# Two quantised FFNs around attention on eight cores: scales of h and z in one instruction pair, and z moved in the order of the engines

**Profiler page.** The page is one execution under the profiler, slowest core; times in us unless marked ns, Lnnn a source line. Parts: engine busy times, 40 slices in busy tenths (PEclk is TensorE's granted clock), DMA queues, the critical chain, the costliest instruction groups (busy, mean ns, idle before and its releaser), DMA issues. The chain is left out here.

```text
span 679.0 us, 9831 instructions; the slowest of 8 cores (676.9 to 679.0 us)
## 1 busy us (share of the span) xinstructions
PE 634.2 (93%) x3224; PEld 301.6 (44%) x3224; DVE 570.9 (84%) x1088; ACT 432.7 (64%) x815; POOL 150.1 (22%) x214
## 2 busy tenths in 40 slices
PE   0698999999889999999999999999999999997997
PEld 0565777777645432233333333322333323264775
DVE  6989978897459999999999999999999992888773
ACT  3554455675553677777777777777777777833332
POOL 4454354441134400000101000001001001135421
PEclk9999999999999999999999999999999999999899
DMA  8200000000046440300302103003000000000001
GB/s 230 83 2 5 0 1 0 1 1 0 1 126 166 120 82 1 71 9 1 71 9 54 26 1 72 9 2 71 9 1 10 2 1 8 1 1 0 1 16 47
DMA packets 17955, 22.30 MB, mean 33 GB/s; under 512 B 4080, under 2 KB 15088, under 8 KB 17648
## 3 DMA queue, kind: packets, MB, share of 16 engines
q1 hardware_dynamic: 17904, 21.67, 12.9%
HBM read 14.75 MB, written 5.77 MB: 30 GB/s over the span
## 5 line engine op out<-in xcount | busy, mean ns | idle before, releaser
L1552 DVE TENSOR_REDUCE row_max<-ps 128x1 f32<-128x512 f32 x512 | 323.5, 681 | 25.4 <-PE ps L1683 24.7
L1683 PE MATMUL ps<-K,Q 96*128 96x512 bf16 x512 | 191.6, 382 | 1.6 <-DVE qk_rest L1546 1.6
L1771 PE MATMUL ps<-Q,K 99*128 99x512 bf16 x512 | 170.0, 379 | 1.1 <-ACT y L1531 0.7
L1531 ACT ACTIVATE y<-ps 128x512 f32<-128x512 f32 x256 | 131.8, 602 | 37.4 <-PE ps L1771 37.0
L1531 ACT ACTIVATE yT<-ps 128x512 f32<-128x512 f32 x256 | 132.0, 602 | 36.7 <-PE ps L1771 35.4
L1110 PE MATMUL ps<-w_ffn,zT 128*128 128x352 f32 x384 | 118.2, 460 | 4.0 <-DVE h_f L988 2.5
L1683 PEld LDWEIGHTS ps<-K,Q 96*128 96x128 bf16 x512 | 49.4, 97 | 151.1 <-DVE row_max L1552 86.5
L1110 PEld LDWEIGHTS ps<-w_ffn,zT 128*128 128x128 f32 x384 | 71.1, 190 | 40.0 <-issue 2.9
L1771 PEld LDWEIGHTS ps<-Q,K 99*128 99x128 bf16 x512 | 49.5, 98 | 56.0 <-ACT y L1531 7.6
L1692 PE MATMUL ps<-yT,V 128*32 128x512 f32 x512 | 68.2, 605 | 0.5 <-ACT yT L1531 0.5
L1692 PE MATMUL ps<-y,V 128*32 128x512 f32 x512 | 68.2, 605 | 0.0
(11 more groups left out here) (136 smaller groups left out, 633.1 us busy)
## 6 DMA issues: line engine op xcount, KB each, us to landing
k_parts<-qk_part SPq DMA_DIRECT2D x24, 128.0 KB
K<-k_parts SPq DMA_DIRECT2D x7, 384.0 KB, 5.2
x_res<-in_x SPq DMA_DIRECT2D x2, 1024.0 KB, 11.4
K<-k_parts SPq DMA_DIRECT2D x7, 256.0 KB, 5.9
q_parts<-qk_part SPq DMA_DIRECT2D x12, 128.0 KB
Q<-q_parts SPq DMA_DIRECT2D x16, 96.0 KB, 2.2
Q<-q_parts SPq DMA_DIRECT2D x16, 64.0 KB, 2.0
Q<-neg_turned SPq DMA_DIRECT2D x64, 1.5 KB
```

The lines of the kernel that those rows point to most:

```text
L1531: nc.scalar.activation(probs[(DUO * n + c // 2) % PROBS][:, c % 2 * 512:(c % 2 + 1) * 512], ps_s[:, c], ACT.Exp, scale=float(DH) ** -0.5). ...
L1552: nc.vector.tensor_reduce(mx[:, r % SLOTS, kb, t:t + 1], ps_b[:, bank, :], AX.X, ALU.max).then_inc(bank_free, 1)
L1683: nc.tensor.matmul(ps_b[:, bank, :], Q[g % SLOTS][0:PRODUCTS, of * P:(of + 1) * P], K[g % SLOTS][0:PRODUCTS, at:at + 512], start=True, sto ...
L1771: nc.tensor.matmul(ps_s[:, c], K[g % SLOTS][:, e * S + kt * P:e * S + (kt + 1) * P], Q[g % SLOTS][:, at:at + 512], start=True, stop=True). ...
```

**Starting point.**

| what | value |
|---|---|
| time, median of 2 runs | 681.42 us (680.64 to 682.2) |
| profiled execution, its own time | 680.76 us |
| span of its slowest core | 679.0 us (the cores: 676.9 to 679.0) |
| busy: PE, DVE, ACT, POOL | 634.2, 570.9, 432.7, 150.1 us |
| gate and up matmuls (L1110) | x384, 118.2 us busy |
| down matmuls (L1084) | x240, 59.2 us busy |

**Task.**

```python
def fp4_quant_dequant(x):            # blocks of 16 along the last dimension
    scale = jnp.maximum(jnp.max(jnp.abs(xb), -1, keepdims=True) / 6.0, 1e-12)
    idx = jnp.searchsorted(_MID, jnp.abs(xb / scale))
    return (_GRID[idx] * jnp.sign(xb / scale) * scale).reshape(shape)

def fp4_linear(x, w):
    return jnp.einsum('bsk,nk->bsn', fp4_quant_dequant(x), fp4_quant_dequant(w))

def ffn(x, w_gate, w_up, w_down):    # 256 -> 704 -> 256
    return fp4_linear(jax.nn.silu(fp4_linear(x, w_gate)) * fp4_linear(x, w_up), w_down)

x = x + 0.5 * ffn(_layernorm(x), w_gate, w_up, w_down)      # x: 4 x 2048 x 256
x = x + attention(_layernorm(x), w_qkv, w_out)              # 16 heads of 16
x = x + 0.5 * ffn(_layernorm(x), w_gate, w_up, w_down)
```

**Modification.** Scales of h and z are kept side by side (44 + 16 columns), and for a joined tile t one `tensor_scalar` and one `reciprocal` serve h(i) and z(t), with i = t-4 for the first eight tiles of the first FFN and t-3 after that. ScalarE normalises z(i+3) ahead of the copy of hT(i-2) instead of behind it. In the second FFN VectorE rounds the held tile 4 in step 2 ahead of the scales of z(5), ScalarE takes the magnitude of z(5) ahead of the copy of zT(4), z(5) is rounded at the start of step 3, and all Newton steps stand behind GpSimd's product for z(3). At the end of both FFNs PE turns h(tiles-2) ahead of down(tiles-3). The diff, cut:

```diff
+    def scale_of(self, t):
+        return self.j_scale[:, self.joined[t] % 2, :] if t in self.joined else self.zscale[:, t % 2, :]
+
+    def inv_of(self, t):
+        return self.j_inv[:, self.joined[t] % 2, :] if t in self.joined else self.zinv[:, t % 2, :]
+
+    def largest_joined(self, dve, t):
+        dve.wait_ge(self.z_ready, t + 1)
+        self.nc.vector.tensor_reduce(self.j_amax, blocks_of(self.z[:, t % 2, :]), AX.X, ALU.max,
+                                     apply_absolute_value=True).then_inc(self.z_step, self.Z_STEPS)
+
+    def wait_joined(self, dve, t):
+        dve.wait_ge(self.z_step, (t + 1) * self.Z_STEPS)
+        before = [u for u in self.joined if self.joined[u] < self.joined[t] and (self.joined[t] - self.joined[u]) % 2 == 0]
+        if before:
+            dve.wait_ge(self.pool_z, (max(before) + 1) * self.PZ_STEPS)
...
     def scale_down(self, pool, t):
         b = t % 2
-        pool.wait_ge(self.z_step, (t + 1) * self.Z_STEPS)
+        if t in self.joined:
+            pool.wait_ge(self.h_step, self.joined[t] * self.h_steps + 5)
+        else:
+            pool.wait_ge(self.z_step, (t + 1) * self.Z_STEPS)
...
-            return live(3) and lead.PREPARED <= i + 3 < lead.Z_FROM
+            return live(3) and lead.PREPARED <= i + 3 < lead.Z_FROM and i + 3 not in front.joined
+
+        joined = {}
+        for t in range(tiles):
+            i = t - 4 if t < lead.Z_FROM else t - 3
+            if i >= 0 and t >= lead.PREPARED and lead.HELD not in (t, i + 2):
+                joined[t] = i
...
             def _(act):
                 def step(i, q, live):
-                    if live(1) and i + 1 != lead.HELD:
+                    if i + 1 == lead.HELD:
+                        front.magnitude_act(act, i + 2)
+                    if live(1):
                         front.keep_act(act, i + 1, ps_zT)
...
                         front.magnitude_act(act, i + 2)
-                    if i + 1 == lead.HELD:
-                        front.keep_act(act, i + 1, ps_zT)
-                        front.magnitude_act(act, i + 2)
+                    if late_z(i, live):
+                        lead.wait_norm(act, i + 3)
+                        front.normalise_act(act, i + 3)
                     if live(-TURN):
                         act.wait_ge(hT_turned, i - TURN + 1)
...
                         nc.scalar.copy(hT[:, c[0] * P:(c[-1] + 1) * P], ps_hT[:, 0:len(c) * P]).then_inc(hT_kept, 1)
-                    if late_z(i, live):
-                        lead.wait_norm(act, i + 3)
-                        front.normalise_act(act, i + 3)
...
-                    if live(2) and lead.HELD not in (i + 1, i + 2):
+                    if live(2) and i + 2 != lead.HELD:
                         front.add(dve, i + 2)
...
                     if i + 2 == lead.HELD:
                         front.scales(dve, i + 2)
-                    if i + 1 == lead.HELD:
-                        front.add(dve, i + 2)
-                        front.subtract(dve, i + 2)
...
+                    width = HB
+                    if here and i in joined_at:
+                        front.largest_joined(dve, joined_at[i])
+                        width = ALL
...
-                        nc.vector.tensor_scalar(hscale[:, q, :], hamax[:], SHRINK / 6.0, TINY, ALU.mult, ALU.max).then_inc(h_step, 1)
+                        if i in joined_at:
+                            front.wait_joined(dve, joined_at[i])
+                        nc.vector.tensor_scalar(scale[:, q, 0:width], amax[:, 0:width], SHRINK / 6.0, TINY, ALU.mult, ALU.max).then_inc(h_step, 1)
                     if here:
                         link(4)
-                        nc.vector.reciprocal(hinv[:], hscale[:, q, :]).then_inc(h_step, 1)
-                    if late_z(i, live):
+                        nc.vector.reciprocal(inv[:, q, 0:width], scale[:, q, 0:width]).then_inc(h_step, 1)
+                    if i + 2 == lead.HELD:
+                        front.add(dve, i + 2)
+                        front.subtract(dve, i + 2)
+                    if late_z(i, live) and i + 3 not in joined:
                         front.scales(dve, i + 3)
...
-                    if i + 2 == lead.HELD:
-                        front.add(dve, i + 2)
-                        front.subtract(dve, i + 2)
...
+                turn_h(tiles - 2)
                 down(tiles - 3)
-                turn_h(tiles - 2)
...
-    def gpsimd_early(self, pool, i):
-        if i == 0:
-            self.norm.newton(pool, 1, CHUNK, NQ, range(1))
-
     def gpsimd_step(self, pool, i):
         if i == 0:
-            self.norm.newton(pool, 1, CHUNK, NQ, range(1, 3))
+            self.norm.newton(pool, 1, CHUNK, NQ, range(3))
```

More of the change, by code:

```diff
@@ L720, in __init__, with join @@
         self.turned, self.kept, self.gu_done = sem("zT_turned"), sem("zT_kept"), sem("gu_done")
+        self.joined = {}
+    def join(self, joined, amax, scale, inv, h_step, h_steps):
+        self.joined, self.j_amax, self.j_scale, self.j_inv, self.h_step, self.h_steps = joined, amax, scale, inv, h_step, h_steps
+    def scale_of(self, t):
[11 more added lines that the diff above has]
+            dve.wait_ge(self.pool_z, (max(before) + 1) * self.PZ_STEPS)
     def wait_z_free(self, engine, t):
@@ L796, in scale_down @@
         b = t % 2
-        pool.wait_ge(self.z_step, (t + 1) * self.Z_STEPS)
-        self.nc.gpsimd.tensor_tensor(blocks_of(self.zs[:, b, :]), blocks_of(self.z[:, b, :]), spread(self.zinv[:, b, :], D), ALU.mult).then_inc(self.z_scaled, 1)
+        if t in self.joined:
+            pool.wait_ge(self.h_step, self.joined[t] * self.h_steps + 5)
+        else:
+            pool.wait_ge(self.z_step, (t + 1) * self.Z_STEPS)
+        self.nc.gpsimd.tensor_tensor(blocks_of(self.zs[:, b, :]), blocks_of(self.z[:, b, :]), spread(self.inv_of(t), D), ALU.mult).then_inc(self.z_scaled, 1)
     def scale_up(self, pool, t):
@@ L805, in scale_up @@
             pool.wait_ge(self.turned, t - 1)
-        self.nc.gpsimd.tensor_tensor(blocks_of(self.zq[:, b, :]), blocks_of(self.zr[:]), spread(self.zscale[:, b, :], D), ALU.mult).then_inc(self.pool_z, 1)
+        self.nc.gpsimd.tensor_tensor(blocks_of(self.zq[:, b, :]), blocks_of(self.zr[:]), spread(self.scale_of(t), D), ALU.mult).then_inc(self.pool_z, 1)
     def turn(self, pe, t, ps_zT):
@@ L858, in ffn_phase @@
         hq, hT = m.hq, m.hT
-        hamax, hinv = sb("h_amax", [P, HB]), sb("h_inv", [P, HB])
-        hscale = sb("h_scale", [P, 2, HB])
+        ALL = HB + D // BLK
+        amax, inv, scale = sb("h_amax", [P, ALL]), sb("h_inv", [P, 2, ALL]), sb("h_scale", [P, 2, ALL])
+        hamax, hinv, hscale = amax[:, 0:HB], inv[:, :, 0:HB], scale[:, :, 0:HB]
         ps_gu = m.ps[:, 0:4]
@@ L899, in early_scales @@
         def early_scales(i, live):
-            return live(3) and lead.PREPARED <= i + 3 < lead.Z_FROM
+            return live(3) and lead.PREPARED <= i + 3 < lead.Z_FROM and i + 3 not in front.joined
[4 more added lines that the diff above has]
+                joined[t] = i
+        front.join(joined, amax[:, HB:ALL], scale[:, :, HB:ALL], inv[:, :, HB:ALL], h_step, H_STEPS)
+        joined_at = {i: t for t, i in joined.items()}
         if tail is not None:
@@ L1000, in step @@
                         link(2)
-                        nc.vector.tensor_reduce(hamax[:], blocks_of(h[:]), AX.X, ALU.max, apply_absolute_value=True).then_inc(h_step, 1)
+                        nc.vector.tensor_reduce(hamax, blocks_of(h[:]), AX.X, ALU.max, apply_absolute_value=True).then_inc(h_step, 1)
+                    width = HB
+                    if here and i in joined_at:
+                        front.largest_joined(dve, joined_at[i])
+                        width = ALL
                     lead.fill(dve, i)
@@ L1018, in step @@
                         link(5)
-                        nc.vector.tensor_tensor(blocks_of(hs[:, q, :]), blocks_of(h[:]), spread(hinv[:], I), ALU.mult).then_inc(h_step, 1)
-                    if i + 2 == lead.HELD:
-                        front.add(dve, i + 2)
-                        front.subtract(dve, i + 2)
+                        nc.vector.tensor_tensor(blocks_of(hs[:, q, :]), blocks_of(h[:]), spread(hinv[:, q, :], I), ALU.mult).then_inc(h_step, 1)
                 lead.vector(dve, lambda i: at(step, i))
```

**Predicted.** The prediction took PE to bound the kernel where the joined scales act, and ScalarE's order to decide. It summed 681.4 + 3.0 + 2.1 - 2.5 - 0.3 = 683.7 us, between 679.0 and 688.0.

**Effect.** New time over old: 1.0018, so close to no change.

| | before | after |
|---|---|---|
| time, median | 681.23 us (34 runs) | 682.76 us (35 runs) |
| ratio, with its 95% interval | | 1.0018 (1.0011 to 1.0025) |
| spans of the cores in the profiled execution | 676.9 to 679.0 us | 676.3 to 680.6 us |

The kernel is slower by 0.18%, 1.2 us (0.0018 x 681.23). Some executions of every kernel here are longer because some cores show a lower mean granted clock, often near 0.957, and the ratios leave them out. The small difference is what is left of larger ones. On the mean of the eight cores of the two profiled executions the change loses 4.4 us in the middle of the first FFN and gains 0.8 us in its ramp (its first tiles), 2.7 us in the second FFN and 0.2 us at the end. The page after: busy time, then PE's busy share and the granted clock in slices of 17 us.

A forecast was written before the change was run, and what follows sets the result against it.

The forecast's parts named there:

- central step: First FFN, ScalarE: z(8), waiting for the second norm, stands ahead of the copy of hT(3), which then ends near 89.55.
- PE was to stand still for 3.5 us behind z(8): First FFN: PE's turning of z(7) waits 3.5 us for hT(3)'s copy; about 0.5 us comes back: +3.0 us.
- The clock was to fall after it: First FFN, after the 3.5 us idle: 7 us at half speed cost some 3.5 us; at six in ten, +2.1 us.
- The joined scales were put at 0: Steady first FFN: a 0.17 us scale and 0.25 us reciprocal off VectorE shorten nothing PE waits for: 0.
- the next gate/up matmuls were to start 3.6 us sooner: Second FFN: next gate/up start near 628.8 instead of 632.46, -3.6 us; about -2.5 us on average.
- The reason given: Second FFN: rounding z(4) ahead of z(5)'s scales has it ready about 2.5 us earlier.
- Later Newton steps were to push the first h product: Second FFN: later Newton steps push GpSimd's first h product; new idle ahead of the third tile's matmuls may lower the clock.
- Turning h(6) sooner at the end: At the end: PE turns h(6) ahead of the third-last down product, -0.3 us.

**Why the prediction came near, and where its steps missed.**

The forecast was 683.7 us, 2.3 us above the kernel before; measured was 682.76 us, 1.2 us above it by the ratio. Its central step held. The main cause of the slowdown is the place of z(8) in ScalarE's program: it waits for the Newton steps of the second norm, which end on GpSimd at 88.27 us, and the change put it ahead of a copy that PE needs. With that one instruction put back the kernel took 678.34 us, 0.9953 of the kernel before, where the whole change is at 1.0018: 0.65%, or 4.4 us, hang on it. From the gate/up matmuls of tile 3 to those of tile 15 it had 98.5 us in place of 102.6. With only the late z's, z(8) among them, moved ahead of the copies of hT in the kernel before, the time was 685.66 us (1.0056), so no other part of the change is needed for the loss. The rest of the change was a gain: with z(8) and the second FFN's Newton steps both put back, one execution took 676.48 us, with no interval to it.

Step by step:

- PE was to stand still for 3.5 us behind z(8), with about 0.5 us coming back: +3.0 us. This step held. The trace after has 3.35 us of waiting for the copy. With PE kept busy by idle matmuls during the wait, so that only the wait counts, the stretch from tile 3 to tile 15 took 2.9 us more than before.
- The clock was to fall after it, 3.5 us at six chances in ten: +2.1 us. It fell on seven cores of eight and cost 1.7 us, not 3.5; here the mean over 7.7 us was 0.78. The size was taken from the second FFN of the kernel before on its slowest core, where seven microseconds ran at 0.52 of full clock. Five other cores of that same execution had 0.76 over the same seven, which is 1.7 us (0.24 x 7). Both sizes exist in the first FFN too: with only the z's moved, two cores had 16 matmuls in 7.5 us, which cost them 2.8 us. The chance was set too low and the size twice too high. That the product, 2.1 us, came near the measured 1.7 us is luck. The stretch on one of the five (the third number from the end is the clock):

```profile
625.50:632.50 7.00, 6.45 (x25) 5.21 (x26) 6.25 (x12) 2.46 (x5) 4.17 (x4) 0.76 0.00 0
```

- The joined scales were put at 0. This is the step that missed most. It is right for the steps where PE is never idle: from tile 4 to tile 7 of the second FFN, the last three steps, the change alters nothing (24.5 us before and after). But in the ramp of the first FFN PE waits for the product of silu and up on VectorE, and there the shorter chain gave 0.8 us, from tile 1 to tile 3 22.8 to 21.9 us on every core; with joining alone taken out it was 22.8 us again on the cores with a full clock. The pair has a price of its own at z(8), for which h(5)'s scale and reciprocal now wait too. With z(8) put back behind the copy, tile 3 to tile 15 still takes 0.5 us more than before, and that is shared in unknown parts with the new place of z(9). I had read the price of VectorE's work from the steady part only.
- In the second FFN the next gate/up matmuls were to start 3.6 us sooner than on the slowest core before, 2.5 us with the chance of a new fall of the clock. It is 3.7 us on cores like that one and 2.7 us on average from tile 1 to tile 4 (25.6 to 27.1 us before, mean 26.3; 23.4 or 24.3 us after, mean 23.6). The reason given was that z(4), the held tile, is rounded 2.5 us sooner. It holds in part. Its rounding began 17.7 us after tile 1's matmuls before, 16.0 us in the changed kernel, and 15.2 us with the Newton steps put back. That order is worth 1.0 us when the clock is full and the Newton steps are where they were (23.6 us with only the z's moved, 22.6 us for the whole change with the Newton steps put back), and moving z(5) gives 0.6 us more. The later Newton steps take 0.8 us of it back. The largest part, near 1.9 us by what is left of 2.7 us, is the clock that no longer falls behind PE's wait.
- Later Newton steps were to push the first h product, with new idle time of PE and perhaps a lower clock. Both came. Rounding h(1) waited 1.77 us for GpSimd's product of h(0), and on two cores 16 gate/up matmuls then took 6.66 us. With the Newton steps put back the time was 681.54 us (0.9993), 1.7 us less.
- Turning h(6) sooner at the end was put at -0.3 us: from tile 7's gate/up to the last down matmul it is 16.4 us, after 16.6 us.

The sum is 1.1 us too high (+2.3 against +1.2 us), and the ramp's 0.8 us, for which it had nothing, is the largest single part.

**What to carry to other kernels.**

An engine's program is a queue, and moving a consumer of a rare, late event (here a norm that ends once per half of the tiles) ahead of a copy that is needed in every step passes that one wait to everybody behind the copy: check a reordering in the step where its input comes last, not in the typical one. Price the same instruction separately in the ramp and in the steady part; less work on an engine that is slack in the one may count in the other. And when two short waits of TensorE are weighed against each other, count the slow matmuls behind them too: here the idle time and the clock were of the same order. Read the price of such a fall from all cores: it was 0.52 of full clock over seven microseconds on one core of the kernel before and 0.76 on five others.

**What the runs showed of the hardware.**

- The same idle time does not always bring the clock down. After 3.35 us of waiting seven cores had 16 matmuls in 6.20 to 6.59 us and one had 4.90 us, in one execution; with only the z's moved in the kernel before it was up to 7.54 us on one core and 4.90 us on another. On a core where it fell it was still 1.00 during the wait and 0.50 from 2.0 to 4.0 us after PE had begun again. Twelve matmuls of no use in the wait, 2.84 us long, kept the clock up on all eight cores and took back 1.7 us.
- One VectorE instruction, the sum that rounds h (two inputs, 128x704 f32), took 0.89 us in the changed kernel, with no such product beside it, and 1.84 us with the Newton steps put back, when it began 0.29 us after a 1.39 us product on GpSimd: 619.14 against 618.85. From the end of that product at 620.24 to its own end at 620.98 it is 0.74 us, so it advanced little, if at all, while the product ran. The Trainium skill ("SBUF — State Buffer", Who interferes with whom) says that a VectorE instruction with two SBUF inputs contends with a GpSimd instruction that reads SBUF, and that the port pair which the two engines share is an exclusive lock. The two durations agree with that. So the wait of 1.77 us in the changed kernel replaced in part a slower instruction: of it 0.95 us (1.84 - 0.89) stood in that instruction before, and putting the Newton steps back moved the rounding of h(1), counted from tile 1's matmuls, by 0.8 us only.
